# Five written orders of steps replaced by five others in a fused attention and mixture-of-experts layer

**Trace summary.** The page is one execution under the profiler, slowest core; times in us unless marked ns, Lnnn a source line. Parts: engine busy times, 40 slices in busy tenths (PEclk is TensorE's granted clock), DMA queues, the critical chain, the costliest instruction groups (busy, mean ns, idle before and its releaser), DMA issues.

```text
span 284.0 us, 6305 instructions
## 1 busy us (share of the span) xinstructions
PE 259.5 (91%) x2307; PEld 113.0 (40%) x2307; DVE 225.2 (79%) x312; ACT 219.7 (77%) x518; POOL 126.0 (44%) x260
## 2 busy tenths in 40 slices
PE   0876599989999999899999998999999999999996
PEld 0433355533343232334443433446523334433454
DVE  3563879899999999998999999995799998033342
ACT  1479867878788888999888887875688878888841
POOL 8366559356439607952136335247004424035020
PEclk9999979999999999999999999999999999999999
DMA  7516384111157003709262001022000300120205
GB/s 240 173 36 121 68 132 112 23 21 21 21 56 113 20 2 75 114 1 133 77 186 42 4 1 40 1 58 62 15 0 18 98 3 0 49 65 18 78 18 166
DMA packets 49102, 17.62 MB, mean 62 GB/s; under 512 B 43120, under 2 KB 48560, under 8 KB 49072
## 3 DMA queue, kind: packets, MB, share of 16 engines
q1 hardware_dynamic: 48384, 16.43, 27.5%
q10 hardware_dynamic: 688, 0.79, 0.8%
HBM read 4.46 MB, written 2.10 MB: 23 GB/s over the span
## 4 chain that ended last, share of the span: by engine, by line
PE 64%; DVE 25%; ACT 4%; issue 3%; POOL 3%; POOLq 0%; ACTq 0%
DVE PM L662 23%; PE ps L814 17%; PE ps L795 10%; PE ps L754 8%; PE ps L780 7%; PE ps L833 6%; PE ps L854 5%; PE ps L823 3%; PE ps L852 3%; PE ps L772 2%; PE ps L744 2%; PE ps L841 2%; ACT PR L548 1%; POOL RSTD L399 1%; ACT MIXED L511 1%
## 5 line engine op out<-in xcount | busy, mean ns | idle before, releaser
L548 ACT ACTIVATE PR<-ps 128x512 f32<-128x512 f32 (+1 forms) x320 | 156.2, 558 | 31.5 <-PE ps L795 29.5
L662 DVE TENSOR_REDUCE PM<-ps 128x8 f32<-128x1024 f32 x144 | 166.7, 1216 | 7.0 <-PE ps L780 6.8
L456 POOL TENSOR_SCALAR_AFFINE_SELECT PR<-PR 128x512 f32<-128x512 f32 x64 | 39.9, 638 | 87.9 <-ACT PR L548 87.9
L814 PE MATMUL ps<-PR,VA 128*32 128x512 f32 (+3 forms) x768 | 78.1, 495 | 0.5 <-ACT OA L555 0.4
L795 PE MATMUL ps<-STACKS 64*128 64x512 f16 (+3 forms) x384 | 72.6, 327 | 1.4 <-ACT PR L548 0.5
L780 PE MATMUL ps<-STACKS 64*128 64x128 f16 (+2 forms) x640 | 59.7, 264 | 5.0 <-DVE PM L662 4.3
L795 PEld LDWEIGHTS ps<-STACKS 64*128 64x128 f16 x384 | 23.3, 93 | 52.2 <-ACT PR L548 37.8
L780 PEld LDWEIGHTS ps<-STACKS 64*128 64x128 f16 x640 | 26.1, 95 | 38.0 <-DVE PM L662 27.3
L471 POOL TENSOR_TENSOR HB<-MIXED,GATE 128x512 bf16<-128x512 f32 x16 | 16.5, 1044 | 29.8 <-DVE MIXED L716 29.0
L754 PE MATMUL ps<-WP,XT 128*128 128x392 f32 x64 | 26.9, 557 | 1.6 <-ACT XT L494 1.6
L814 PEld LDWEIGHTS ps<-PR,VA 128*32 128x32 f32 x768 | 16.9, 108 | 26.4 <-issue 25.3
(11 more groups left out here) (92 smaller groups left out, 240.0 us busy)
## 6 DMA issues: line engine op xcount, KB each, us to landing
X<-x SPq DMA_DIRECT2D x8, 256.0 KB, 6.0
out<-X SPq DMA_DIRECT2D x16, 128.0 KB, 1.8
MIXED<-w SPq DMA_DIRECT2D x3, 512.0 KB, 3.8
STACKS<-MT SPq DMA_DIRECT2D x64, 2.0 KB
WP<-w_proj ACTq DMA_DIRECT2D x1, 392.0 KB, 4.1
WO<-wo ACTq DMA_DIRECT2D x1, 256.0 KB, 6.0
STACKS<-MIXED SPq DMA_TRANSPOSE x16, 3.8
MT<-MPW SPq DMA_TRANSPOSE x16, 2.5
```

Of the source, the lines that this page charges most:

```text
L456: mask = g.affine_select(out=blk, in_=blk, compare_op=ALU.is_ge, fill=0.0, base=0, pattern=[[0, GRP], [1, P]], channel_multiplier=-1)
L548: a.activation(PR[:, k % RING, j, 0:width], bank(step)[:, 0:width], ACT.Exp, scale=scale_bits).then_inc(s_exp, 1)
L662: v_.tensor_reduce(spots, two_banks(step).rearrange("p h (a s n) -> p h a s n", a=2, n=P), AX.X, ALU.max).then_inc(m_max, 1)
L814: mm = t_.matmul(o_bank[VW * j:VW * (j + 1), CHUNK - width:CHUNK], VA[:, b * KVH + grp, kb, :], PR[:, n % RING, j, at:at + width], start=i ...
```

**Old kernel.**

- median of 3 runs: 286.12 us (286.11 to 286.59)
- the profiled execution, own time: 285.75 us
- its span: 284.0 us
- granted TensorE clock, mean: 0.994
- TensorE (PE) busy: 259.5 us
- VectorE (DVE) busy: 225.2 us
- ScalarE (ACT) busy: 219.7 us
- GpSimd (POOL) busy: 126.0 us

**Computes.**

```python
xn = _layernorm(x)
x = x + attention(xn, wq, wk, wv, wo) + experts(xn, router_w, w1, w2, w3)

# attention: 16 query heads, 4 key and value heads of 16, rotary embedding, causal
q, k, v = xn @ wq, xn @ wk, xn @ wv
attn = softmax(where(mask, -inf, rope(q) @ rope(k).T / sqrt(16)))
out = (attn @ v) @ wo

# experts: 8 of width 64, the best 2 of each token, weights and tokens in bfloat16
h = silu(xb @ w1[e]) * (xb @ w3[e])
out += score[e] * (h @ w2[e])
```

**Patch.** The five strings are replaced. Each has as many letters of each kind as before; banks, buffers, operations and waits are made from the strings by the same code. Which bank a step gets follows from its new place. Of the two long strings the beginning and the end are shown.

```diff
 ORDER = dict(
     PE=(
-        "xpxxPjjjxxxjxxjjjjmmmmmxxxmmJmJmmJmxmxxmJmJxmmJmsxmJmssmssmssmssmsvssmssmvssmsvmssmJmsmssvsmsssmvmss"
...
-        "ssmvssmsseessEEessvmssmvssvmssEEssevmassmvsrsmssmsvsmssymsssmvssmssmsssvssvavsssyaasessvssyssEEssvss"
-        "vssyasseessvssEEssvsaevsssyssyssrrssvssvssveavEEryaaayayyy"),
+        "pxxPjjxxjxxjjxjxjjmmmmmxxmJmmxJmxmJmmxJmxmxJmmJxmmssJmssmssmsssmvssmsmssvmsssmvsmsssmJmsmssvssmsmvss"
...
+        "svssmsmssvssmeevssEEssmessvmsssErssmEssvmsseavssmmsvssmsaymsssvsmsmssvssmavsmssvsseeEssayyssvssvsssv"
+        "ssEeaEsssysssvsssvssysssvvssEessarrEsssvsseavvyryaEaaayyyy"),
     ACT=(
-        "xNxNxzzjllxxNNzzljjlxxNxjjNjNjjNllzzzxxzzxllJzzJJxxxJJlzxJlsxJssssssssssssssssssvJssssssssssvsssssss"
...
-        "svsassesssssssaaesssssssssssssssssvssssssessseesssssssssesassssssssssvssssssssssssasssaassesssssssss"
-        "ssvassssesessssassesssssssssssevaaaaa"),
+        "xxNNzNlxlzxxjjzNxlzjlxjNxNjjNjjNllzzzxxzzJxzJzxzJlxJlxxJJxlssJsssssslsssssssssssssvJssssssssssssvsls"
...
+        "sssvssssssessssaaesssssssssssssssvssssssssssseessssessssssssssesasssssavssssssssssasssssesseasssssss"
+        "ssvasssessssssssssssseasssssssevaaaaa"),
     DVE=(
-        "nnzWzzpnPjjznjjjjjjmmmmmMmmmmmmmMmmmmMmmmmmMmmmmmmmmmmmmmMmmmmmmmrrbbrbmmmmmmmMmmmmmmmmmmmmmMmmmmmmm"
-        "mmmmrrMbbmgmmmrbmmmMmmmmMmmmmmmmmmMMmmmmmmmmrrbbmmmmmGeMErrbbmmmmmemeEmmmEeeymmmmEEyMrrbbeymmEyeymmm"
-        "mmmmmmmmmeMEEeemmmEEemmrbmmmymmmmMyyEeEyeeEEyeyrrbbeEErbyyyyy"),
+        "nWzzpnnPjnzjzjjjjjjmmmmmmMmmmmmMmmmmmMmmmmmmmmmmMmmmmmmmmMmmmmmmmrrbbrbmmmmmmmmMmmmmmmmmmmmmmmmMmmmm"
+        "mmmmrrbbmmmmrMbgmmmmmMmmmMmmmMmmmmmmmmmmmmmrrbbMmmmmGrmebErbMmmmmmemeEmmmEeeymmmErbmyeyrbEmMmEyeymmm"
+        "mmmmmmmmmMeeEEmemEmErmbemmmymmmmmMEeyyeyEEeyEerrbbEyrbeyEyyyy"),
     POOL=(
-        "nnnjjllnjjlljjRlljjMllqqMMlsssMqssssMsssssllqsssMlqssMslqqlqlssMslsMssMMMcccssssssMEsssssEEsEEMsssss"
-        "EMsEEEEsssMEEsssEEEE"),
+        "nnnjnjlljjlljjRllMjjMlqlqslsMsqMslsqsssMslqslsqssssMslssMqslsMsqlsMlssMMssccsscMsssEsMsssEEsssEEMsss"
+        "EsMEEsssEMEEsssEEEEE"),
     SP=(
-        "kkkkkktkkututtuutkukktutkukktkkuctcctuuttuuwtuwwyytwwuwtwwyyutuywwwwwwyyywwyyyyyyyy"),
+        "kkkkktkutkukktutkutkutukktutukkktctuuctcututwuywwywwtutwuywywytuywyywwwywywwyywyyyy"),
```

More of the change, by code:

```diff
@@ L119 @@
-        "ssmvssmsseessEEessvmssmvssvmssEEssevmassmvsrsmssmsvsmssymsssmvssmssmsssvssvavsssyaasessvssyssEEssvss"
-        "vssyasseessvssEEssvsaevsssyssyssrrssvssvssveavEEryaaayayyy"),
-    ACT=(
-        "xNxNxzzjllxxNNzzljjlxxNxjjNjNjjNllzzzxxzzxllJzzJJxxxJJlzxJlsxJssssssssssssssssssvJssssssssssvsssssss"
-        "ssssssssvsssslsssssssssvssslssssssssssssssssssssssssvssslsssssssssssslssssslssssssssvssslsssssssssss"
-        "ssssssssssssvsssssssssssssssssssssssssssvsssssssssssGsvsssssssessvssssssssssseesssvaasssssesesssssss"
-        "svsassesssssssaaesssssssssssssssssvssssssessseesssssssssesassssssssssvssssssssssssasssaassesssssssss"
-        "ssvassssesessssassesssssssssssevaaaaa"),
+        "pxxPjjxxjxxjjxjxjjmmmmmxxmJmmxJmxmJmmxJmxmxJmmJxmmssJmssmssmsssmvssmsmssvmsssmvsmsssmJmsmssvssmsmvss"
@@ new lines @@
+        "msmssvsmsmssvsmssmvmssvmssmssrrssrsmvmsmssvssmsmsvssmssmsvmsssmvssmvssmsvmsssmvssmsmvssmsmsvmsssmssm"
+        "smssvssmssmsvssmsmssvsmssmvmssvmsssmvssmsrrsmssmsvmsssmvssrsssvmssmsvssvsssvssmssmsmssvssmsmvmsssmvs"
+        "ssmsmssvssmssmsvssmsmsvmsssmssmvmsssmvmssvmsssmvssmsrrsssmvsmssvmssmsvssmsesssrvvsssErmsssmsvssmsmss"
+        "vssmseaemssEvsmssasmvmssseEaeymssvmmsssvrEsssvmsssyreyEssmvssmaEessayyssmvmssvmsssmvmsssvsmmssvsmssm"
+        "svssmsmssvssmeevssEEssmessvmsssErssmEssvmsseavssmmsvssmsaymsssvsmsmssvssmavsmssvsseeEssayyssvssvsssv"
@@ new lines @@
+        "ssEeaEsssysssvsssvssysssvvssEessarrEsssvsseavvyryaEaaayyyy"),
+    ACT=(
+        "xxNNzNlxlzxxjjzNxlzjlxjNxNjjNjjNllzzzxxzzJxzJzxzJlxJlxxJJxlssJsssssslsssssssssssssvJssssssssssssvsls"
+        "sssslsssssvsslsssssssssssvsssssssssssssssssssssvssssssssssssssssssssssslsssssslssssvssssssssssssssss"
+        "ssssssslsssvssssssssssssssssssssssssssssvGssssssssssssvssssssesssvssssssssssssssesaessssvssasesessas"
+        "sssvssssssessssaaesssssssssssssssvssssssssssseessssessssssssssesasssssavssssssssssasssssesseasssssss"
+        "ssvasssessssssssssssseasssssssevaaaaa"),
```

**Outcome.** Run time went down by 1.1%.

The changed kernel takes 283.09 us (median of 4 runs, 281.88 to 283.81), the kernel before 286.12 on the same chip (4 runs, 285.71 to 286.59): ratio 0.9889, 95% interval 0.9849 to 0.993. The forecast was 283.9, within 282.2 to 287.2. The profiled execution took 283.81, with a span of 282.1 and a mean granted clock of 0.988 (before 285.75, 284.0 and 0.994). The span is thus 1.9 us shorter, where 2.3 were forecast, but it isn't shorter where the prediction had it.

A forecast was written before the change was run, and what follows sets the result against it. It took VectorE to set the pace from 60 to 190 us and TensorE from 190; span 284.0 - 1.3 (start) - 1.0 (middle) = 281.7, adjusted to the runs' median, gave 283.9 us, 8-in-10 range 282.2 to 287.2.

The forecast's parts named there:

- The start, 1.3 us: Steps up to the sixth maxima: reordering starts projections and maxima earlier, saving 1.3 us; bounds 3.4 saved to 1.6 lost.
- the clock ... at no difference: TensorE's low clock from 36 to 39 us, about 1 us in all, costs the same under the new order.
- 36 to 60, no difference: Stretch from 36 to 60 us: both orders have two maxima per projection, so no difference; bounds -1.5 to +1.5.
- The tail, 0: After product 79: 10.0 us to the last matmul's end instead of 9.1, but cost 0; bounds -0.3 to +0.7.
- 60 to 190, a third of 3.2 us: Where VectorE sets the pace: 3.2 us of TensorE work moves ahead of the last paced maxima; a third, 1.0 us, saved.
- the 4 that was named as the sign: From 60 to 190 us: TensorE's idle time should be 4 us and not 5.3 if the middle's gain is there.
- From 190 on TensorE is busy 49.16 of 50: From 190 us on: TensorE's own pace takes over, so its remaining work sets the end.
- GpSimd's masks, 0: Rotations moved among the masks delay some masks, each just covered: cost 0, bounds 0 to 3.2 us.
- A: Rival, chance 0.12: GpSimd's moved rotations and casts delay masks past their products, costing 3.6 us; 287.5 us.
- B: Rival, chance 0.15: nothing gained behind 60 us, start's gain eaten by TensorE's pace from 190 or ScalarE waits; 286.1 us.
- C: Rival, chance 0.09: low clock or the hole after j1 makes the start late, middle's 1.0 kept; 287.1 us.
- D: Rival, chance 0.11: VectorE's waits of 36 to 60 go and the full 3.2 us are saved; 280.2 us.

The follow-up runs named there:

- filler: Nine unread matmuls added on TensorE around the first maxima: with the new orders 282.47 us (ratio 0.9875), with the old orders 285.31 us (0.9991).
- New to 175: Changed orders up to about 175 us, then the remaining steps in the old order, against the kernel before: 286.01 us, ratio 0.9993.
- new to 204: Changed orders up to about 204 us, then the remaining steps in the old order, against the kernel before: 285.0 us, ratio 0.9979.

**Why the prediction came out right, and where it did not.**

The forecast, 283.9 us, was 0.8 above the 283.09 measured. It rests on a gain of 1.3 in the start and one of 1.0 in the middle; the first is there on average, the second is not, and a gain that it did not have made up for it.

**The start, 1.3 us.** The mechanism is there: first projection 9.74 (9.7 said), hole of 1.04 + 0.74 near 16 (1.5 said), first maxima's matmuls 29.91 (30.0), first maxima on VectorE 30.56 (30.7), the sixth 36.77 (36.4). The hole near 16 brought no low clock (1.00 up to 33.4 us). The 1.00 that the earlier trace rows show from 10 us on says nothing on the first projections, though: the traces hold the granted clock only from 15.5 us (before) and 12.9 us (after), and the first two projections take 5.18 and 4.45 us where one takes 1.48 later. What failed is the next term, "the clock ... at no difference". The new order meets a longer low stretch (0.50 from 34 to 36 as well, had 1.00), the projection behind the sixth maxima runs in it, and VectorE waits 2.40 us: at m18 0.2 of the lead is left in this pair. But a pair isn't a measure here. Six profiled executions with the new start and no filler have m18 at 52.94 to 55.85, mean 54.8, three with the old at 54.46 to 56.45, mean 55.7: some 0.8 us, less than the spread; 0.9 with the full clock, and 1.3 from the medians (0.9935 and 0.9889). The low clock costs 1.1 us from m0 to m18 before (24.71 for 23.63 with the filler; "about 1 us in all" was said) and 2.6 after (25.29 for 22.73). So the start is worth 0.8 to 1.3 us by three rough measures, and 0.2 in the pair that is shown.

**36 to 60, no difference.** This term was not nothing. From m6 to m18 the new order takes 15.33 us for 17.02 before, and with the full clock in both 15.33 for 16.24. The 0.9 us is hidden in m18, because the new start is slower up to m6 (9.96 us from m0 for 7.69, with the low clock in it).

**The tail, 0.** The last two products end at 269.77 (267.85 + 1.92), and the last matmul at 279.49 (278.46 + 1.03): 9.7 us, where 10.0 was said, and before 9.1. TensorE has no idle time there, so the term is nothing, as said.

**60 to 190, a third of 3.2 us.** This step failed in its place. TensorE is ahead as counted (the exponential of score 192 at 173.74 for 174.70, of score 204 at 181.49 for 183.63), but the maxima are not earlier by it: m18 to m120 takes 149.37 us for 148.49, and TensorE's idle time from 60 to 190 is 5.6 us and not the 4 that was named as the sign. A lead of TensorE can't speed up maxima that VectorE bounds; it is a stock, worth something only when the maxima are over. "New to 175" agrees: with the new start and this lead it is no faster than before (0.9993). Two steps that the prediction had not looked at cost something here: the slower ranks (5.26 for 4.03 us), shown by moving q7, and in some executions the late rows of job 6, shown by moving M6. They are not the 0.9 that this pair loses, though. That falls between m18 and m66 (58.37 us for 57.38), 0.8 of it up to m24, where VectorE waits three times for TensorE, 0.5 us in all; from m66 to m120 the two are level (91.00 and 91.11). In "new to 204", with the same strings there, m18 to m24 takes 6.80 for the 7.69 of after and 6.92 of before, so this loss is not a fixed price of the order, and its cause stays open. From m72 to m78 VectorE stands idle for 1.48 us before and 0.44 after, and the slow ranks fill what that would have given: with q7 moved the stretch takes 11.92 us, 0.9 less than before (12.78).

**"From 190 on TensorE is busy 49.16 of 50"**, and hence sets the pace. This is the sentence that was wrong, and the busy time misled it: from m120 to m143 VectorE sets the pace in the kernel before (34.6 us for 23 maxima and what stands between, 33.8 of 36 us busy), and TensorE has time to spare that its row doesn't show. I had compared the strings at m117 and at m121, found them level but for one score, and stopped; 22 maxima later they differ by 3.8 us of work. The 2.6 that this gave are about what the start and the middle were forecast to bring together (2.3). So the time was right in part by luck: the start's gain was nearly eaten in this pair, the middle's was nothing, and the one that came was in no term of the sum.

**GpSimd's masks, 0.** Right in the main. The waits of the kernel after in which products wait for a mask, weight loads alone:

```profile
PEld ps L814 <- POOL PR L456: 1.3, 5, 0.3
```

Before it is 0.5 us in two waits. The prediction's sign for A was more than 0.5 in all, and 1.3 is more; but no matmul of TensorE waits for a mask, none of the waits is over 0.3, and nothing of A's 3.6 us is seen.

Of the rivals, B had half of the truth (nothing of 60 to 190 was gained, but the start was not eaten by TensorE's pace behind 190), C had the longer low clock of the start but not its size, and D is not what happened. That the best of the experiments comes near D's 280.2 is chance: it has a filler and two steps moved.

**What to carry to other kernels.**

When orders are compared, count what each engine has issued at the last step of every stretch in which another engine sets the pace, to the end and not only where the busy shares change: work that the neighbour of the engine that sets the pace has done by the last of these stretches is the gain, work done ahead in the middle is only a stock. A busy share near 100% on TensorE does not say that it is the bound; the number of matmuls in the same window, or the bound engine's row, does. A step moved in one queue is paid for in the others: look up what stands behind it and what it waits for in every string, and move them together. The hole that a misplaced step opens in TensorE's work is also not its whole price: the three that arose here behind the start, of 2.9, 3.0 and 6.0 us, were each followed by a low clock.
